# Banded attention scores from one precomputed product of the query and key weights

**Profiler page.** One profiled execution on the slowest core, in us unless ns is written; L12 is line 12 of the kernel. 1 busy time (PEld: TensorE's weight loads), 2 busy tenths in 40 slices (PEclk: granted clock), 3 DMA queues, 4 the chain that ended last, 5 costly groups with the idle time before them and its releaser, 6 DMA issues.

```text
span 2779.0 us, 45204 instructions; the slowest of 8 cores (2759.5 to 2779.0 us)
## 1 busy us (share of the span) xinstructions
PE 2376.4 (86%) x13098; PEld 930.4 (33%) x13098; DVE 1224.6 (44%) x2294; ACT 1276.1 (46%) x1564; POOL 297.1 (11%) x278
## 2 busy tenths in 40 slices
PE   2577587998989998998999989999999998988973
PEld 1222133333333333333333333333333333333431
DVE  3533235635474436624465333643335522166335
ACT  1132142334444455455665566656777566821020
POOL 0100021102010111002010010100101000011012
PEclk9688799999999999999999999999999999999986
DMA  8399895367335843375335663356633355222720
GB/s 202 61 216 231 208 212 154 103 220 201 127 106 167 254 127 106 118 250 168 122 114 167 215 172 107 109 172 198 182 112 115 116 176 189 91 84 99 268 89 30
DMA packets 175317, 427.64 MB, mean 154 GB/s; under 512 B 49008, under 2 KB 57200, under 8 KB 174960
## 3 DMA queue, kind: packets, MB, share of 16 engines
q1 hardware_dynamic: 168176, 399.59, 45.5%
q0 software_dynamic: 6912, 25.17, 6.1%
HBM read 389.04 MB, written 60.82 MB: 162 GB/s over the span
## 4 chain that ended last, share of the span: by engine, by line
PE 68%; DVE 13%; DMA 8%; issue 7%; ACT 3%; DVEq 1%; SPq 0%; POOL 0%; ACTq 0%; POOLq 0%
PE F L631 27%; PE F L655 11%; PE O L608 9%; PE S L592 9%; PE F L640 8%; DMA wb<-w 3%; ACT at L532 2%; PE F L615 2%; DVE st L750 2%; DVE st L751 1%; PE F L621 1%; DVE of L864 1%; PE F L672 1%; PE F L665 1%; DMA kvd<-kst 1%
## 5 line engine op out<-in xcount | busy, mean ns | idle before, releaser
L532 ACT ACTIVATE at<-S 128x1024 bf16<-128x1024 f32 (+3 forms) x1152 | 1033.2, 950 | 897.0 <-PE S L592 895.1
L631 PE MATMUL F<-fq,w 128*128 128x512 bf16 x3072 | 734.3, 388 | 32.4 <-DMA w<-wgu 10.6
L631 PEld LDWEIGHTS F<-fq,w 128*128 128x128 bf16 x3072 | 287.0, 99 | 445.0 <-issue 149.8
L608 PE MATMUL O<-at,kv 128*64 128x512 bf16 (+3 forms) x2304 | 347.0, 382 | 79.1 <-DVE of L864 78.8
L592 PE MATMUL S<-qh,kv 64*128 64x512 bf16 (+3 forms) x2304 | 347.6, 375 | 73.3 <-DVE qh L851 42.9
L655 PE MATMUL F<-w,h 128*128 128x512 bf16 x1536 | 372.0, 391 | 42.8 <-DMA w<-wd 25.4
L488 POOL TENSOR_TENSOR rs<-ve,half 128x1 f32<-128x1 f32 x160 | 114.1, 714 | 2005.2 <-DVE ve L755 2005.1
L640 PE MATMUL F<-w,fm 128*128 128x512 bf16 x1024 | 250.9, 394 | 54.1 <-DVE fm L913 51.0
L552 ACT ACTIVATE sg<-F 128x512 f32<-128x512 f32 x192 | 114.7, 597 | 306.4 <-PE F L631 298.2
L921 DVE SCALAR_TENSOR_TENSOR sg<-F,sg 128x512 f32<-128x512 f32 x192 | 132.4, 689 | 273.2 <-ACT sg L552 272.6
L631 PE MATMUL F<-fm,w 128*128 128x512 bf16 x1024 | 237.7, 382 | 9.5 <-DVE fm L913 7.6
(11 more groups left out here) (65 smaller groups left out, 1455.2 us busy)
## 6 DMA issues: line engine op xcount, KB each, us to landing
w<-wb SPq DMA_DIRECT2D x464, 512.0 KB, 4.1
kv<-kvd SPq DMA_DIRECT2D x288, 256.0 KB, 3.6
wb<-w SPq DMA_DIRECT2D x48, 512.0 KB, 12.4
x<-XIN SPq DMA_DIRECT2D x32, 512.0 KB, 7.9
XOUT<-x SPq DMA_DIRECT2D x32, 512.0 KB, 5.4
w<-wgu POOLq DMA_DIRECT2D x24, 512.0 KB, 11.7
kvd<-vst SPq DMA_DIRECT2D x32, 256.0 KB, 6.1
kvd<-kst SPq DMA_DIRECT2D x8, 1024.0 KB, 7.5
```

Source lines behind the costliest of these rows:

```text
L532: a.activation(out=G.at[g % 4][:, :, 0:n], in_=G.S[g % 2][:, :, 0:n], func=AF.Sigmoid, scale=0.5).then_inc(G.sa, 1)
L608: mm = t.matmul(G.O[64 * h:64 * h + 64, q0:512], values[:, v0:v0 + 64], G.at[g % 4][:, h, 0:512 - q0], start=p == 0, stop=p == 4 * b + 3, ...
L631: mm = t.matmul(G.F[u.bank][:], weights(load)[:, w0 + dc * 128:w0 + dc * 128 + 128], fm[:, dc, :], start=dc == 0, stop=dc == 7)
```

**Starting point.**

| what | before |
|---|---|
| median of 3 runs | 2777.77 us |
| the profiled execution: its own time | 2780.81 us |
| its span, slowest core | 2779.0 us |
| TensorE matmul busy | 2376.4 us (86%), 13098 matmuls |
| TensorE weight load busy | 930.4 us (33%) |
| VectorE busy | 1224.6 us (44%) |
| ScalarE busy | 1276.1 us (46%) |
| GpSimd busy | 297.1 us (11%) |
| chain of work that ended last | TensorE 68%, VectorE 13%, DMA 8%, issue 7%, ScalarE 3% |
| DMA | 427.64 MB, 154 GB/s over the span |

**Computes.**

```python
x = x + _L0_attn_ref(_layernorm(x), ...)      # 16 heads of 64, causal, sigmoid for softmax, no weights
x = x + _L0_ffn_ref(_layernorm(x), ...)       # gated, hidden width 3072, int32 weights
x = x + _L1_attn_ref(_layernorm(x), ...)      # below
x = x + _L1_ffn_ref(_layernorm(x), ...)       # ternary weights, quantised input

def _L1_attn_ref(x, W_qkv, b_qkv, ln_w, ln_b):
    qkv = x @ W_qkv + b_qkv
    q, k, v = jnp.split(qkv, 3, axis=-1)
    scale = np.sqrt(C * ATTN_SPAN)            # 512
    scores = jnp.einsum('bid,bjd->bij', q, k) / scale
    scores = scores * _band_mask(T, ATTN_SPAN, x.dtype)   # the last 256 keys, no softmax
    out = jnp.einsum('bij,bjd->bid', scores, v)
    return _layer_norm(out, ln_w, ln_b)
```

**Modification.** With A = Wq Wk' the scores x Wq Wk' x' need no keys: the transposed normalised input takes their place. A is made on chip once, between the first attention of block 0 and its dense work, at the position of the norms there: items "pr" (16 banks of 8 matmuls) and "pc" (Wk bq, which "q" adds as its bias, Wq bk and bq bk). ScalarE copies each bank into xq, and A goes to HBM tensor ad. Per block the four loads of Wq become four loads of A, the four loads of Wk go away, "q" makes x A from the ring kl, where the transposes of the input now land, "k" is gone, and "r" makes one row over the queries, x (Wq bk) + bq bk, which each score bank adds with a matmul of one row of ones. Wq and Wk are read transposed, in 32 bits with conversion, ahead of the first weight loads, into h, vl and kl, which are not yet in use.

```diff
-LOADS = 64
-L_WD, L_QK, L_V, L_WT = 24, 48, 56, 60
-TILES = 52
+LOADS = 60
+L_WD, L_QK, L_V, L_WT = 24, 48, 52, 56
+TILES = 44
...
     out += [(1.8, ("q", b, o)) for o in range(8)]
-    out += [(1.8, ("k", b, o)) for o in range(8)]
+    out.append((1.8, ("r", b, 0)))
     out += [(1.8, ("v", b, i)) for i in range(8)]
...
-    streams = [(1.02, 1.12, spread(prep_items(1))), (1.14, 2.0 - LEAD, attention_items(1)),
+    product = [(1.8, ("pr", 0, n)) for n in range(16)] + [(4.0, ("pc", 0, 0))]
+    streams = [(1.0, 1.08, product), (1.02, 1.12, spread(prep_items(1))), (1.14, 2.0 - LEAD, attention_items(1)),
...
@@ sync_program @@
+        elif kind == "pr" and i % 2:
+            wait_freed(e, G, ("pr", 0, i - 1))
+            wait_freed(e, G, ("pr", 0, i))
+            n = i // 2
+            e.dma_start(out=G.ad[:, :, n * 128:(n + 1) * 128].rearrange("t p j -> p t j"),
+                        in_=G.xq[n % 2][:].rearrange("p (t j) -> p t j", t=8)
+                        ).then_inc(G.ast[n % 2], 16)
...
@@ gpsimd_program @@
             if i == 0:
                 e.wait_ge(G.xl[3], 16)
+                for n in range(4):
+                    e.dma_start(out=G.wk_at[n], in_=G.wkt[n]).then_inc(G.al, 16)
+                    e.dma_start(out=G.wq_at[n], in_=G.wqt[n]).then_inc(G.al, 16)
             convert(P.load[i])
...
@@ scalar_program @@
+        if kind == "pr":
+            n = i // 2
+            wait(a, G.ast[n % 2], 16 * (n // 2))
+            a.activation(out=G.xq[n % 2][:, i % 2 * 512:i % 2 * 512 + 512], in_=F[:], func=AF.Copy
+                         ).then_inc(freed, 1)
...
+        elif kind == "r":
+            a.activation(out=G.srow[:], in_=F[0:1, :], func=AF.Identity, bias=G.bb[:, 1:2],
+                         scale=1.0 / 512.0).then_inc(freed, 1)
...
@@ tensor_program @@
+    def turned(b, dc):
+        k0 = 4 * b % 6 * 128
+        if k0 <= 256:
+            return ((G.kl[:, dc, k0:k0 + 512], 0, 512),)
+        return ((G.kl[:, dc, 512:768], 0, 256), (G.kl[:, dc, 0:256], 256, 512))
+
+    def product(n, u):
+        it, jh = divmod(n, 2)
+        for oc in range(8):
+            wq, wk = G.wq_at[it // 2], G.wk_at[oc // 2]
+            w0, k0 = (it % 2 * 8 + oc) * 128, oc % 2 * 1024 + jh * 512
+            mm = t.matmul(G.F[u.bank][:], wq[:, w0:w0 + 128], wk[:, k0:k0 + 512], start=oc == 0,
+                          stop=oc == 7)
+        mm.then_inc(G.pf, 1)
+
+    def bias_products(u):
+        bq, bk = G.b2
+        F = G.F[u.bank]
+        for n in range(8):
+            for oc in range(8):
+                k0 = oc % 2 * 1024 + n * 128
+                t.matmul(F[:, 2 * n:2 * n + 2], G.wk_at[oc // 2][:, k0:k0 + 128], bq[:, oc, :],
+                         start=oc == 0, stop=oc == 7)
+            for oc in range(8):
+                w0 = (n % 2 * 8 + oc) * 128
+                t.matmul(F[:, 16 + 2 * n:18 + 2 * n], G.wq_at[n // 2][:, w0:w0 + 128], bk[:, oc, :],
+                         start=oc == 0, stop=oc == 7)
+        for n in range(16):
+            mm = t.matmul(F[0:1, 32:34], bq[:, n // 2, n % 2:n % 2 + 1], bk[:, n // 2, :],
+                          start=n == 0, stop=n == 15)
+        mm.then_inc(G.pf, 1)
+
+    def scored(b, load, w0, u):
+        for dc in range(8):
+            for keys, lo, hi in turned(b, dc):
+                mm = t.matmul(G.F[u.bank][:, lo:hi], weights(load)[:, w0 + dc * 128:w0 + dc * 128 + 128],
+                              keys, start=dc == 0 and lo == 0, stop=dc == 7 and hi == 512)
+        mm.then_inc(G.pf, 1)
+
+    def row(b, u):
+        for dc in range(8):
+            for keys, lo, hi in turned(b, dc):
+                mm = t.matmul(G.F[u.bank][0:1, lo:hi], G.wtk[:, dc:dc + 1], keys, start=dc == 0 and lo == 0,
+                              stop=dc == 7 and hi == 512)
+        mm.then_inc(G.pf, 1)
...
             mm = t.matmul(G.F[u.bank][:, 0:SW[j]], G.kl[:, dc, k0:k0 + 128],
-                          G.h[:, dc * 512 + q0:dc * 512 + q0 + SW[j]], start=dc == 0, stop=dc == 7)
+                          G.h[:, dc * 512 + q0:dc * 512 + q0 + SW[j]], start=dc == 0, stop=False)
+        mm = t.matmul(G.F[u.bank][:, 0:SW[j]], G.ones[:], G.srow[:, q0:q0 + SW[j]], start=False,
+                      stop=True)
...
@@ vector_program @@
+            if kind == "t2":
+                fm, k0 = G.kl, (4 * b + i) % 6 * 128
```

More of the change, by code:

```diff
@@ L145, in order @@
     return seq + merged(*streams)
-USES_BANK = ("pt", "ot", "t1", "g", "u", "t2", "q", "k", "v", "s", "o", "t3", "z")
+USES_BANK = ("pt", "ot", "pr", "pc", "t1", "g", "u", "t2", "q", "r", "v", "s", "o", "t3", "z")
 NORMS = ("pa", "a1", "a2", "ap", "a3")
@@ L155, in loads_of @@
         return [LOADS * b + i]
-    if kind in ("q", "k"):
-        return [LOADS * b + L_QK + 4 * (kind == "k") + i // 2]
+    if kind == "q":
+        return [LOADS * b + L_QK + i // 2]
     if kind == "y":
@@ L180, in __init__ @@
         n = which % LOADS
-        self.tile = n if n < L_WD else L_WD + (n - L_WD) % 12 if n < L_QK else n - 12
-        self.converts = which < L_WT and not L_WD + 12 <= which < L_QK
+        self.tile = (n if n < L_WD else L_WD + (n - L_WD) % 12 if n < L_QK else
+                     None if n < L_V else n - 16)
+        self.converts = which < L_WT and not L_WD + 12 <= which < L_V
 class Plan:
@@ L286, in __init__ @@
         self.wd = ein("wd", [12, 128, 2048], I32)
-        self.wqk = ein("wqk", [8, 128, 2048], F32)
+        self.wqt = ein("wqt", [4, 128, 2048], F32)
+        self.wkt = ein("wkt", [4, 128, 2048], F32)
         self.wv = ein("wv", [4, 128, 2048], F32)
@@ L293, in __init__ @@
         self.wb = mid("wb", [TILES, 128, 2048], BF16)
+        self.ad = mid("ad", [8, 128, 1024], BF16)
         self.kvd = mid("kvd", [8, NB, 128, 1024], BF16)
@@ L301, in __init__ @@
         self.half = sb("half", [128, 1], F32)
+        self.b2 = [sb(f"b2{n}", [128, 8, 2], BF16) for n in "qk"]
+        self.cq = sb("cq", [128, 8], F32)
+        self.wtk = sb("wtk", [128, 8], BF16)
+        self.wtf = sb("wtf", [128, 8], F32)
+        self.bb = sb("bb", [1, 2], F32)
+        self.srow = sb("srow", [1, 512], BF16)
+        self.ones = sb("ones", [1, 128], BF16)
         self.x = [sb(f"x{i}", [128, 4, D], F32) for i in range(3)]
@@ L324, in __init__ @@
         self.w = [sb(f"w{i}", [128, 2048], BF16) for i in range(WRING)]
+        vl = self.vl.ap().rearrange("p t d -> p (t d)")
+        klf = self.kl.ap().rearrange("p c k -> p (c k)")
+        self.wk_at = [self.h[:, n * 2048:(n + 1) * 2048] for n in range(4)]
+        self.wq_at = [vl[:, n * 2048:(n + 1) * 2048] for n in range(3)] + [klf[:, 4096:6144]]
         self.st6 = [sb(f"st6{i}", [128, 12], F32) for i in range(JOBS)]
@@ L343, in __init__ @@
         self.ldr = sem("ldr")
+        self.al, self.b2d, self.pcd, self.pce = map(sem, "al b2d pcd pce".split())
+        self.ast = [sem(f"ast{i}") for i in range(2)]
         self.tun, self.tst = sem("tun"), [sem(f"tst{i}") for i in range(2)]
@@ L457, in sync_program @@
             wait_slot(e, G, one)
+            if one.tile is None:
+                m = i % LOADS - L_QK
+                if i == L_QK:
+                    e.wait_ge(G.ast[0], 64)
+                    e.wait_ge(G.ast[1], 64)
+                e.dma_start(out=G.w[one.slot][:].rearrange("p (t x) -> p t x", t=2),
+                            in_=G.ad[2 * m:2 * m + 2].rearrange("t p x -> p t x")
+                            ).then_inc(G.wl[one.slot], 16)
+                continue
             if i < LOADS and i >= L_WT:
@@ L493, in convert @@
         n = one.tile
-        src = (G.wgu[n] if n < 24 else G.wd[n - 24] if n < 36 else G.wqk[n - 36] if n < 44 else
-               G.wv[n - 44])
+        src = G.wgu[n] if n < 24 else G.wd[n - 24] if n < 36 else G.wv[n - 36]
         e.dma_start(out=G.w[one.slot][:], in_=src).then_inc(G.wc[one.slot], 16)
@@ L537, in scalar_program @@
         a.activation(out=G.con[n][:], in_=G.con[n][:], func=AF.Sign).then_inc(G.sgn, 1)
-    a.wait_ge(G.scl, 2)
+    a.wait_ge(G.scl, 1)
     for item in P.seq:
@@ L543, in scalar_program @@
             continue
-        if kind not in ("g", "q", "k", "o"):
+        if kind not in ("pr", "g", "q", "r", "o"):
             continue
@@ L548, in scalar_program @@
         a.wait_ge(G.pf, u.number + 1)
-        if kind == "g":
+        if kind == "pr":
[3 more added lines that the diff above has]
+                         ).then_inc(freed, 1)
+        elif kind == "g":
             if i > 1 or b:
@@ L554, in scalar_program @@
         elif kind == "q":
+            if b == 0 and i == 0:
+                a.wait_ge(G.pcd, 5)
             a.activation(out=G.h[:, i * 512:(i + 1) * 512], in_=F[:], func=AF.Identity,
[L556 to L568, removed]
+                         bias=G.cq[:, i:i + 1], scale=1.0 / 512.0).then_inc(freed, 1)
+        elif kind == "r":
+            a.activation(out=G.srow[:], in_=F[0:1, :], func=AF.Identity, bias=G.bb[:, 1:2],
```

(90 more changed lines are left out.)

**Predicted.** The prediction took TensorE to bound the kernel from block 1, with DMA nearly full in most of the first six slices. It summed -93 + 52 - 4 = -45 us to 2732 us, range 2706 to 2760.

**Effect.** The kernel now needs 1.3% less time.

The changed kernel took 2746.64 us (median of 4 runs) against 2781.27 us for the kernel before in the same comparison: a ratio of 0.9872, 95% interval 0.9846 to 0.9899, which is 36 us less. The profiled execution took 2747.97 us, with a span of 2746.4 us on its slowest core.

The account below looks back on a forecast made before the run.

Parts of the forecast that it names:

- the likeliest of the three: The whole kernel's outcome: faster was given 0.90, within 0.3% 0.05, slower 0.05.
- Work taken from TensorE there comes off the end almost in full: From block 1 on: dropping one of two equal projections, 512 of 1024 matmuls, saves its busy time, 119 us.
- DMA stands at 2 to 6 tenths from block 1 on: From block 1: DMA at 2 to 6 tenths while TensorE, at 8 and 9 nearly throughout, bounds the kernel.
- The added row and the halved queries: In the blocks: making the row costs 15 us; adding it to scores and splitting queries in blocks 1, 4, 7, 11 us.
- The start: Before block 0's dense work: product, bias matmuls and early loads, less idle time filled, cost 35 + 18 - 13 + 12 = 52 us.
- The product Wq Wk': Between first attention and first dense work: 128 matmuls at 0.27 us take 35 us.
- The bias sums: Between first attention and first dense work: 144 matmuls, each loading a whole weight tile, at 0.126 us take 18 us.
- The norms hid under the product: Between first attention and first dense work: TensorE's 13 us idle for the norms can be filled by the added work.
- The eight loads of Wq and Wk ahead: At the start, first on the GpSimd queue: they disturb the next stores and loads of keys, an estimated 12 us.
- The 4 us from DMA in block 0: In block 0's DMA-bound stretch: eight 512 KB stores leave and may give back 4 us.
- The strongest way to the other side: At the start: loads delay attention about 45 us, half-pace product costs 35 us, a fifth of the saving is lost; near 2820 us.

**Why the prediction was right, and where its sum was not.**

The time, 2746.6 us, lay in the range of 2706 to 2760 us, and faster was the likeliest of the three; the forecast fall of 45 us was 36 us. The main cause of the outcome is as forecast in kind: leaving the keys out pays in every block, and the start takes a good part back. In numbers: the kernel before, with only its key projection left out, ran at 0.9713 of its time, 80 us less. The changed kernel ran at 0.9872, 36 us less, so what the change adds costs 44 us. In the two traces those 44 us stand at the start: the first matmul of the gated layer (the gate matmul) came at 161.3 us in the changed kernel and at 119.0 us in the kernel with the projection left out, and from there to the end they took 2585.1 and 2586.6 us. That equality alone does not prove that nothing added is paid later, because the stretch behind depends on the start: with the added loads issued later, the gate matmul came 25.6 us earlier and the rest took 2732.1 - 135.7 = 2596.4 us, 11 us longer (slowest core in each trace).

That the time was hit so closely was in part luck: the saving and the price of the additions were both put too high, and within the start one term was too large and another too small.

- **"Work taken from TensorE there comes off the end almost in full": this step failed.** The prediction priced the projection at its busy time, 119 us. Leaving it out paid 80 us. In the traces 111 us went from the group of the query and key matmuls, but TensorE's other groups, the same in number, grew by 22.5 us, and its idle time grew by 15 us: the waits for ScalarE's sigmoids rose from 30 to 61 us, while others fell. With the matmuls alone cut to an eighth, and copies, loads and places of the attention steps kept, 32 us came of 104 us: each stretch of one projection bank and two attention steps fell from 2.93 to 2.41 us and was then set by ScalarE's two sigmoids and a copy. TensorE was the busiest engine there, 19.2 of 20 us, but ScalarE stood at 16.7 of 20 us beside it, and that gap, not TensorE's busy time, was what could be won in that stretch. The Trainium skill, page "Perfetto Trace Analysis", section "Identifying the Most-Contended Engine", says that matmul busy time is a poor measure of how near TensorE is to its roofline, because matmuls are pipelined. Here, too, busy time misled: 111 us less in that group became 88.5 us less for TensorE as a whole; whether pipelining makes that difference no run shows. The reading that DMA stands at 2 to 6 tenths from block 1 on was not exact either: four of the slices behind the sixth show 7 or 8.
- **The added row and the halved queries: sized too low in busy time, too high in effect.** Forecast were 26 us; the row measures 28 us busy, and the halved queries 5.5 us more than half of the former group. The halves are not shown to cost anything: whole queries without keys beside them took 126.7 us, the partly halved ones 124.4 us. Without the row the time fell by only 8 us, not clear of the noise, and by 21 us at the far ends of both intervals. Removal and additions, -119 + 26 = -93 us in the prediction, were -80 us and a price between nothing and 21 us.
- **The start: 52 us forecast, 47 us in the trace, from other parts.** The product Wq Wk' was forecast at 35 us and measured 30.5 us. The bias sums, 144 short matmuls with bq and bk, were forecast at 18 us, at 0.126 us each from a group of transposes that stood alone, and took 3.8 us, 0.026 us each. The norms hid under the product as forecast: in all, product and bias sums delay the gate matmul by 21 us where 40 us were forecast. The eight loads of Wq and Wk ahead were forecast at 12 us, as a disturbance of stores and loads, and cost 26 us. They held the first attention back for their whole length: the last load of the start landed 29 us later than before (62.1 against 33.3 us), and the first attention began 30 us later; 4 us of it arose before the first store, as GpSimd issues these loads ahead of its part in the norms. VectorE's wait for a store of values rose from 13 to 28 us; with the loads issued after the first chunks of keys it was 13 us again, the gate matmul came 25.6 us earlier and the kernel took 19 us less. So the term for the product was too large and the one for the loads too small, and the errors cancelled.
- **The 4 us from DMA in block 0** is not told apart by any run.
- **The strongest way to the other side** had the loads hold up the attention for their whole length, about 45 us, and the product run at half pace. The first was right in its mechanism and too high in its size: 30 us at the start of the attention, 26 us at the gate matmul. The second did not happen: the mean granted clock between 123 and 155 us, where the product stands, was 1.00, the upper level of 2.4 GHz, and the product ran at 0.25 us a matmul.

What stays open: why TensorE's other groups are 22.5 us longer in busy time once the projection is gone, how much of the 80 us the key loads give, which go with the projection, and how the 44 us divide between product and row. The loads' part is the firmer: 19 us was shown by moving them. With a product of an eighth of its matmuls the kernel took 4 us less, which the noise covers.

**What to carry to other kernels.**

Do not price work removed from the busiest engine by its busy time alone: set the next engine's time per item beside it. With the order of the items and ScalarE's work kept, only the gap between the two came off here, 0.52 us for 1.6 us of matmuls. Work that is prepared once is paid at the start, where there may be no slack behind which to hide it; loads for it should be issued after the short stores and loads that the first stage waits for, as these share the DMA engines though another queue issues them. To learn what a removal is worth, remove the whole item, with its copies, its loads and its place in the order: the matmuls alone gave 32 us, the item 80 us.

**What the runs showed of the hardware.**

A store in small pieces suffers out of proportion beside large converting loads. The store of values, 256 KB in pieces of 256 bytes, is issued by SyncE while loads of the GpSimd queue are under way. In the kernel before, with five such loads, the first two stores took 17.6 and 16.1 us from issue to landing; in the changed kernel, with thirteen, 32.5 and 40.1 us. Issued behind the loads, a store took 4.6 us before and 2.8 us after. The Trainium skill, page "DMA: Bandwidth & Descriptors", section "Queues, rings and completion order", says that each DMA engine goes round the queues with work for it packet by packet. The trace agrees: from 24 to 60 us in the changed kernel both queues moved nearly the same number of packets, but those of the loads (q0) were about fifteen times as large (packets, MB, share of the DMA engines):

```profile
q0 software_dynamic: 1435, 5.22, 97.3%
q1 hardware_dynamic: 1361, 0.34, 7.0%
```

So the store goes on, but by one small piece for each large one, and most of its time is theirs: in the kernel before, 1688 packets of that queue passed in the 4 us from 34 us on, with the loads done, against 428 in the 12 us from 20 us on, beside them. A store in larger pieces was not tried.

Matmuls with two moving columns and a new weight tile each followed one another at (159.09 - 155.33) / 144 = 0.026 us. Transposes with 128 columns in the same stretch took 0.45 us for eight, from their start to that of the next matmul (139.73 to 140.18 us), 0.056 us each; the 0.126 us of the first block's start is that of eight standing alone.
